# Sixteen turned items a chunk instead of twelve, all of K's high parts shown in PSUM, and GpSimd on the last chunk's low parts

**Trace summary.** How to read it: one execution, slowest core, us unless ns; L and a number is a source line. 1 busy time by engine, 2 the same in 40 slices (tenths; PEclk the granted TensorE clock), 3 DMA queues, 4 the chain that set the end, 5 groups by cost and what they waited for, 6 DMA issues and landing times.

```text
span 759.0 us, 20659 instructions
## 1 busy us (share of the span) xinstructions
PE 715.6 (94%) x7552; PEld 466.2 (61%) x7552; DVE 653.8 (86%) x604; ACT 512.8 (68%) x3297; POOL 488.1 (64%) x518
## 2 busy tenths in 40 slices
PE   0379999999999999999999999999999999999998
PEld 0245666666666666666666666666666666666886
DVE  3668999999989999999999999999999999995421
ACT  6457684777567784778487758785677667884642
POOL 6777777777777777777777777777777777000000
PEclk9969999999999999999999999999999999999999
DMA  7742122222222232213421232222322224251000
GB/s 228 246 102 56 27 70 62 64 56 70 56 68 57 52 73 64 61 27 74 89 61 27 70 75 57 50 70 55 69 55 69 57 66 119 51 185 59 11 1 0
DMA packets 48573, 53.28 MB, mean 70 GB/s; under 512 B 14740, under 2 KB 35604, under 8 KB 48472
## 3 DMA queue, kind: packets, MB, share of 16 engines
q1 hardware_dynamic: 32088, 35.16, 16.5%
q0 software_dynamic: 16384, 16.81, 10.5%
HBM read 31.07 MB, written 4.20 MB: 46 GB/s over the span
## 4 chain that ended last, share of the span: by engine, by line
PE 68%; POOL 20%; issue 8%; DVE 2%; DMA 1%; DVEq 0%; POOLq 0%
PE t_ps L564 30%; PE z_ps L576 19%; POOL landing L506 14%; PE t_ps L554 7%; POOL nat L506 6%; PE x_ps L531 3%; PE t_ps L611 2%; PE t_ps L613 2%; PE t_ps L612 2%; DVE product L819 2%; PE t_ps L627 1%; PE t_ps L629 1%; PE t_ps L628 1%; DMA landing<-tbl,ids_sb 1%; PE x_ps L585 0%
## 5 line engine op out<-in xcount | busy, mean ns | idle before, releaser
L819 DVE TENSOR_TENSOR product<-t_ps,xt 128x1024 f32<-128x1024 f32 x368 | 436.0, 1218 | 28.7 <-PE t_ps L564 25.5
L506 POOL DMA_INDIRECT landing<-tbl,ids_sb x384 | 366.2, 954 | 117.1 <-issue 115.9
L687 ACT ACTIVATE product<-product 128x64 f32<-128x64 f32 x1536 | 368.6, 246 | 47.2 <-DVE product L819 42.7
L687 ACT ACTIVATION_READ_ACCUMULATOR product<-product 128x1 f32 x1536 | 294.2, 192 | 0.0
L564 PE MATMUL t_ps<-x_hi,k_hi 64*128 64x256 f32 x1600 | 249.8, 309 | 6.8 <-DVE x_lo L785 6.0
L564 PEld LDWEIGHTS t_ps<-x_hi,k_hi 64*128 64x128 f32 x1600 | 152.8, 187 | 157.5 <-DVE product L819 94.7
L564 PE MATMUL t_ps<-x_hi,k_lo 64*128 64x256 f32 x1600 | 227.0, 280 | 0.0
L564 PE MATMUL t_ps<-x_lo,k_hi 64*128 64x256 f32 x1600 | 226.6, 280 | 0.0
L576 PE MATMUL z_ps<-product,selector 128*32 128x512 f32 x1600 | 214.6, 609 | 0.0
L564 PEld LDWEIGHTS t_ps<-x_hi,k_lo 64*128 64x128 f32 x1600 | 153.8, 189 | 1.9
L564 PEld LDWEIGHTS t_ps<-x_lo,k_hi 64*128 64x128 f32 x1600 | 153.1, 188 | 0.0
(11 more groups left out here) (47 smaller groups left out, 387.6 us busy)
## 6 DMA issues: line engine op xcount, KB each, us to landing
xe<-xt SPq DMA_DIRECT2D x128, 64.0 KB
xe<-xt SPq DMA_DIRECT2D x64, 128.0 KB
k_raw<-kern SPq DMA_DIRECT2D x15, 512.0 KB, 4.1
landing<-tbl,ids_sb POOLq DMA_INDIRECT x384
z_raw<-z_scratch SPq DMA_DIRECT2D x4, 1024.0 KB, 8.7
nat<-tbl,ids_sb POOLq DMA_INDIRECT x128, 2.4
z_scratch<-z_stage SPq DMA_DIRECT2D x8, 256.0 KB
z_scratch<-z_stage SPq DMA_DIRECT2D x32, 36.0 KB
```

Of the source, the lines that this page charges most:

```text
L506: pool.indirect_dma_start(out=to[:, t, a, :], out_offset=None, in_=tables[f][:, :], in_offset=bass.IndirectOffsetOnAxis(ap=ids_sb[:, c * T ...
L687: last = act.activation(place, place, ACT.Copy, accum_out=z_nat[:, c % 2, t, row:row + 1])
L819: dve.tensor_tensor(out, t, x, op=ALU.mult).then_inc(products_done, 1)
```

**Old kernel.**

| what | value |
|---|---|
| median of 3 runs | 761.23 us (759.8 to 762.68) |
| the profiled execution | 761.08 us, span 759.0 us |
| PE busy | 715.6 us (94%) |
| DVE busy | 653.8 us (86%) |
| ACT busy | 512.8 us (68%) |
| POOL busy | 488.1 us (64%) |

**Reference program.**

```python
e = stack([tbl_f[ids[:, f]] for f in range(32)], axis=1)      # 2048 x 32 x 64, float32
row, col = triu_indices(32, k=1)                              # 496 pairs of fields
z = einsum('bni,oni,bno->bn', e[:, row], kernel, e[:, col])   # one number a pair and sample
h = concatenate([z, dense_ctx], axis=1)                       # 496 + 16 = 512
h = maximum(h @ W_top1 + b_top1, 0)                           # 512
h = maximum(h @ W_top2 + b_top2, 0)                           # 256
y = h @ W_top3                                                # 2048 x 1
```

**Change tried.** Four more of the 62 items of a chunk are turned, at new places; those places are NAT_AT, where the key is the index of a pair of fields. FOUR_AT moves by one item. All 16 parts of K, not the first eight, are copied from their rounded form into PSUM and subtracted from there, and all are split before the first contraction. The low parts of the first four pieces of dense operands, made in the last chunk, move from VectorE to GpSimd, behind its gathers.

```diff
-NAT_AT = {4: (4, 8), 6: (12, 17), 8: (21, 26), 10: (31, 36), 12: (41, 45), 14: (50, 54)}
+NAT_AT = {4: (3, 6), 6: (9, 13), 8: (17, 20), 10: (24, 28), 12: (32, 36), 13: (40, 44), 14: (47, 50), 15: (53, 56)}
-FOUR_AT = (-12, -8, -4, 2, 10, 18, 28, 41)
-FIRST_FOUR_AT = (-1, -1, 2, 5, 10, 16, 27, 38)
+FOUR_AT = (-12, -8, -4, 3, 11, 19, 29, 42)
+FIRST_FOUR_AT = (-1, -1, -1, 3, 11, 17, 28, 39)
-K_BEHIND_FOUR = (8, 11, 14, 16)
-K_BY_PSUM = 8
+K_BEHIND_FOUR = (10, 14, 16)
-PIECE_ITEMS = (38, 43, 53, 58)
+PIECE_ITEMS = (38, 43, 50, 53)
...
+            for n in range(len(PIECE_ITEMS)):
+                raw, hi, lo = mlp_pieces[n]
+                pool.wait_ge(mlp_hi_made, n + 1)
+                pool.tensor_tensor(lo, raw, hi.bitcast(F32), op=ALU.subtract).then_inc(first_lo_made, 1)
...
                 if g == 0:
-                    pe.wait_ge(k_split_done, K_BY_PSUM)
-                if c == 0:
-                    pe.wait_ge(k_split_done, max(K_PLACE[step] for step in steps_of(j)) // 8 + 1)
+                    pe.wait_ge(k_split_done, K_PARTS)
...
             def layer1(c, outs):
-                pe.wait_ge(mlp_lo_made, wide_piece(c) + 1)
+                if c:
+                    pe.wait_ge(mlp_lo_made, wide_piece(c) - len(PIECE_ITEMS) + 1)
+                else:
+                    pe.wait_ge(first_lo_made, len(PIECE_ITEMS))
...
             def round_k(n):
                 act.wait_ge(k_loaded[n], 16)
                 act.activation(k_part(k_hi, n), k_part(k_raw, n), ACT.Copy).then_inc(k_rounded, 1)
-                if n < K_BY_PSUM:
-                    act.wait_ge(k_rounded, n + 1)
-                    if n >= T_SLOTS:
-                        act.wait_ge(k_split_done, n - T_SLOTS + 1)
-                    act.activation(k_in_psum(n), k_part(k_hi, n).bitcast(F32), ACT.Copy).then_inc(k_shown, 1)
+                act.wait_ge(k_rounded, n + 1)
+                if n >= T_SLOTS:
+                    act.wait_ge(k_split_done, n - T_SLOTS + 1)
+                act.activation(k_in_psum(n), k_part(k_hi, n).bitcast(F32), ACT.Copy).then_inc(k_shown, 1)
...
             def split_k(n):
-                if n < K_BY_PSUM:
-                    dve.wait_ge(k_shown, n + 1)
-                    hi = k_in_psum(n)
-                else:
-                    dve.wait_ge(k_rounded, n + 1)
-                    hi = k_part(k_hi, n).bitcast(F32)
-                dve.tensor_tensor(k_part(k_lo, n), k_part(k_raw, n), hi, op=ALU.subtract).then_inc(k_split_done, 1)
+                dve.wait_ge(k_shown, n + 1)
+                dve.tensor_tensor(k_part(k_lo, n), k_part(k_raw, n), k_in_psum(n), op=ALU.subtract).then_inc(k_split_done, 1)
...
-                if g - 2 - (CHUNKS - 1) * N_ITEMS in PIECE_ITEMS:
-                    split_piece(PIECE_ITEMS.index(g - 2 - (CHUNKS - 1) * N_ITEMS))
```

More of the change, by code:

```diff
@@ L359, in build @@
         mlp_hi_made = sem("mlp_hi_made")
+        first_lo_made = sem("first_lo_made")
         mlp_lo_made = sem("mlp_lo_made")
@@ L381, in k_in_psum @@
         def k_in_psum(n):
-            return t_ps[:, n % T_SLOTS].rearrange("p a s n -> p (a s n)").rearrange("p (s n) -> p s n", s=8)
+            return t_ps[:, n % T_SLOTS].rearrange("p a s n -> p (a s n)").rearrange("p (s n) -> p s n", s=8)[:, :min(8, NS - 8 * n), :]
         def z_bank():
@@ L618, in layer2 @@
                 if c == 0:
-                    pe.wait_ge(mlp_lo_made, W2_PIECE + 1)
+                    pe.wait_ge(mlp_lo_made, W2_PIECE - len(PIECE_ITEMS) + 1)
                 pe.wait_ge(h1_lo_made, (c + 1) * 4)
```

**After the run.** The kernel needs nearly the same time, 0.34% more.

The changed kernel takes 763.22 us (median of 10 runs, 762.8 to 765.83) beside 761.29 us for the kernel before (759.25 to 763.18). The ratio is 1.0034 with a 95% interval of 1.0021 to 1.0046: slower, by 0.34%, which is small but outside the interval. A steady chunk became longer, the start became later, and the last chunk and the dense layers behind it gave a part back.

What follows compares the result with a forecast made beforehand. VectorE was taken to set the pace, with TensorE close behind. From 761.2 us, steady chunks gave -9, the start +1 and the last chunk -4, about 749 to 750; ScalarE's extra roundings took one back: 751 us, between 740 and 764.

Steps and rivals of the forecast that it cites:

- Left of 3.3 us is about 1.3 us in each of seven chunks: Steady chunks: of 3.3 us above the floor, 2 us go to late x_hi; the remaining gain totals -9 us.
- 78.8 us from the busy share of one window: Pair phase before the change: chunk length, taken from VectorE being busy 95.82 of 100 us.
- floor of 75.5: Pair phase: VectorE's 62 products and eight x_lo subtractions keep a chunk from going below about 75.5 us.
- Most of those 25.5 us can go: Whole kernel: VectorE's 25.5 us of waiting for TensorE mostly vanish, as TensorE gets four lighter items a chunk.
- ScalarE's backlog: Chunk's end: turned items three apart leave ScalarE 3.4 us for 3.8 us of work; VectorE waits 2 us a chunk.
- The start: +1 forecast: Before the first contraction: splitting all K parts first gives a start near 46 us, counted as +1 us.
- the 2.5 us a part: Start: eight more K splits at about 2.5 us each, following the eighth at 24.49 us.
- The prediction's way to a slower kernel: Chunk ends and start: backlog costs 4 us or more a chunk, cold TensorE 5 us; about 767 us; slower 0.15.
- GpSimd on the low parts: -4 forecast: Last chunk: four splits of about 1.2 us leave VectorE for an idle GpSimd, -4 us.
- the 10 us of the forecast: Whole kernel: the gain expected in going from 761.2 us to the predicted 751 us.

**Why the prediction was wrong.**

The forecast was 751 us, faster, with 740 to 764 as the range. The measured 763.22 us lie at the range's upper end and on the other side of the 761.29 us of the kernel before. Beside the later runs named here the kernel before took 761.32 us, and 759.71 us beside the last two (745.51 and 766.05 us), which ran on another chip.

**The main cause.** Turning four more items a chunk does relieve TensorE, and it was worth 1.64 us a chunk: with the two new waits taken away (one of them by leaving out most of ScalarE's sums for the extra items) a steady chunk takes 78.15 us instead of 79.79. But in the changed kernel those two waits cost 2.43 us a chunk, which makes it 80.58. A four is the rows of four fields, and its low part is what VectorE makes of it before TensorE can use it. One (1.35 us a chunk) is that the seventh four's low part is made two items ahead of its first use, so that TensorE waits 1.3 us for it; with that four two items earlier and nothing else changed the kernel took 754.63 us. The other (1.07 us a chunk) is that ScalarE, busy summing turned items at the chunk's end, takes a turned four 2.8 us late, and VectorE waits 1.43 us for it; with most of the extra items' sums left out the kernel took 755.73 us. With either one away the kernel is faster than before. The later start adds to them: the changed kernel was 2.8 us late at the first chunk's mark, lost 4.2 us more up to the last chunk's, and had 3.9 us left of it at the end.

**The step that failed: the places of the fours.** The prediction reckoned "Left of 3.3 us is about 1.3 us in each of seven chunks". It never set the fours' new places against the items that first use them. The new list of turned items moved the first use of the seventh four from 33 to 32, and its own place went from 28 to 29. Four items of distance became two, with TensorE wanting to run two to three ahead. This cost of 8.6 us was in no term. The sum also began from too short a chunk: it took 78.8 us from the busy share of one window, and the marks show 79.79, so the gain per chunk was sought in 3.3 us where 4.3 stood above its floor of 75.5.

**"Most of those 25.5 us can go" was too much.** Those were VectorE's waits for TensorE. Even with both new waits and the limit by gathers out of the way, VectorE waited 14.9 us for TensorE between 100 and 660 us, in pieces of up to 0.7 us. The longest, of 0.68 us, stand where a turned four, a sum of two items and a contraction follow each other on TensorE (0.66, 1.07 and about 0.7 us) with only three slots between the engines. That lighter items elsewhere don't help there is my reading; no run tried it.

**ScalarE's backlog: right mechanism, size too large.** The prediction put it at the end of a chunk, where turned items stand three apart, at 2 us a chunk. The wait is 1.43 us, once a chunk, and taking it away shortens the chunk by 1.07 us. In the last chunk 1.6 us more are waits for product slots.

**The start: +1 forecast, 2.8 measured.** The prediction had the first product at about 48 us and it came at 51.01 us. The later K parts came every 3 us or so, not every 2.5: between the eighth split at 24.60 us and the end of the last at 49.3 us lie eight parts, the last of half size, with two fours. Of these 24.7 us ScalarE stood still for 6.2 us because K's parts had not arrived: splitting all of K first makes the start wait for K's last transfer, and the 2.5 us a part had no such wait in them. The forecast's own working gave 97 us where the kernel before had 98.00, a gain, and yet counted +1. The size is loose: with this same start the first chunk's mark stood between 99.82 and 102.13 us in six profiled executions, and the medians differ by 3.4 us. The 3.4 us are those by which the changed kernel with the old start was faster (759.81 us). The prediction's way to a slower kernel, a TensorE that starts cold, is not what happened: the granted clock of the changed kernel's profiled execution was 1.00 throughout.

**GpSimd on the low parts: -4 forecast, -2.8 measured,** as measured with the four splits back on VectorE (766.05 us); there they partly fill waits that VectorE has anyway in that chunk. GpSimd takes 2.40 us for one, VectorE 1.22 us, and it had time. The Trainium skill ("Trainium Architecture — The Big Picture", section "The five engines, in one table") calls GpSimd two times slower than VectorE for streaming elementwise work, and this trace agrees.

**A limit that the prediction didn't see.** It took 75.5 us of VectorE's work as the floor of a chunk. GpSimd's gathers need 80.0 us (64, one each 1.25 us), and the kernel before, at 79.79 us, lived off a lead. Its page showed it, in part 4, where GpSimd has 20% of the chain of work that ended last; in the changed kernel's chain it is not listed:

```profile
PE 68%; POOL 20%; issue 8%; DVE 2%; DMA 1%; DVEq 0%; POOLq 0%
```

```profile
PE 70%; ACT 17%; DVE 6%; DMA 3%; issue 3%; SPq 1%; DVEq 0%
```

The gathers did not cause the measured slowdown, since the changed chunk of 80.58 us is slower than they are. But with both new waits away it took back what they had cost: 754.81 us, no better than one alone, and 745.51 us once a fourth of most fours' gathers was left out (about 7.8 us of the difference are the gathers' by the chunks' marks). With all its gathers the kernel without both waits stood 6.5 us under the kernel before, so the 10 us of the forecast were not reached even then.

**What to carry to other kernels.**

When a list of places in a software pipeline changes, put every producer's place beside its consumer's again and count the steps between them: where the leading engine would be further ahead than that distance, it waits in every round. Before taking the busiest engine's work as the floor of a round, multiply out the pace of the engine that only issues transfers, gaps included. And when two fixes each help and together don't, compare the length of one round, not the total; it shows whether one hides the other or a third limit has come in.

**What the runs showed of the hardware.**

An indirect gather of 128 rows keeps GpSimd for 0.94 us and is followed by 0.30 us in which it waits for nothing that the profile shows, in all runs, whatever the other engines do: 1.25 us from start to start. An accumulating ScalarE activation of 64 columns is two instructions, of 0.25 and 0.19 us, that overlap: one pair every 0.24 us. GpSimd's subtractions of 128 x 1024 numbers beside VectorE's products left those at 1.21 to 1.22 us.
